# Splits first on VectorE, key magnitudes and the first key loads on ScalarE, smaller key loads, value rows scaled with their copy

## The chip, the core and the metric

One core of a Trainium2 chip runs the whole program. The metric is the device time of one execution in microseconds; the median of several is compared.

## What is computed

One transformer layer on 1024 tokens of width 128. The reference, cut to what matters here:

```python
qkv = (x @ w_qkv.T).reshape(B, N, 3, H, D).transpose(2, 0, 3, 1, 4)     # x is layer-normed; H = 16, D = 8
extra_k, extra_v = (kv[0], kv[1])                                        # from ctx_2048: 6404 rows of 2 x 128
k = jnp.concatenate([extra_k, k], axis=2)
v = jnp.concatenate([extra_v, v], axis=2)
attn = jnp.einsum('bhnd,bhmd->bhnm', q * scale, k)
attn = jax.nn.softmax(attn, axis=-1)
out = jnp.einsum('bhnm,bhmd->bhnd', attn, v)
...
x = x + tanh(g_xattn) * (out @ w_proj.T + b_proj)
x = x + tanh(g_ffn) * top1_mixture_of_8_experts(layernorm(x))
```

Each of 16 heads attends from 1024 queries to 7428 keys (1024 of its own and 6404 of the context). The second half, the experts, is not touched by the change.

## The kernel before, in words

**Keys and queries in parts.** A float32 q or k is kept as three bf16 parts whose sum is the float32 value. The parts are stacked on the partitions (48 rows of a head: six products of parts, 8 dims each), with three more rows that hold the bound below, so that one bf16 matmul over 51 partitions gives float32 scores. A split of a block of 512 columns goes through four places: part 1 is a copy to bf16 (`part1`, L1023, ScalarE), the rest is the difference (`split_early`, L1256, VectorE), part 2 is a copy of the rest (L1042, ScalarE), part 3 the difference again (`part3`, L595, GpSimd). The blocks are numbered by `ORDER` (L379): 0 and 1 are q, 2 and 3 are the kernel's own keys (tiles 0 to 7, a tile is 128 keys), and 4 to 16 are context keys, four tiles each from tile 8 on, turned by TensorE (`context_block`, L688). Blocks 0 to 7 are split ahead of attention (`EARLY_BLOCKS`), blocks 8 to 16 within it by `split_block` (L1171) on VectorE and GpSimd, at steps 0, 4, 8, 17, 28, 39, 50, 61 and 72 (`BLOCK_STEPS`).

**Through DRAM.** The three parts of a block lie in one of four slots. SP writes them to `k_parts` or `q_parts` (`write_parts`, L454, L460), and loads them again in stacked form (`load_queries` L419, `load_keys` L410 with its DMA at L417, always 12 DMAs). For head group 0 the keys come in chunks, `K_CUTS = (0, 8, 24, 32, 40, 48, 56, 59)` in tiles; chunk 0 needs blocks 2 and 3, chunk 1 (tiles 8 to 23) blocks 4 to 7, and so on. `load_chunk` (L462) waits until these writes have landed. SP's order is written out by hand (L475 to L520), and SP waits in place for each part 3.

**The bound.** Softmax needs no running maximum, as an upper bound on each score is subtracted in the matmul: |q| summed per head, times the largest |k|. For the largest |k|, VectorE reduces the raw context keys `ctx_k` (five stages of 10 tiles, `largest`, L1250, L1253), the tail of 4 keys (L1280) and then the six columns (L1282); TensorE turns the result (L893), VectorE takes the maximum (L1289 to L1291), TensorE multiplies with |q| (L898), and VectorE splits the negated bound in three (L1294 to L1298). SP writes it to `bound_rows` (L484) and loads it as the last three rows of the queries (L489). The first scores wait for it (`bound_in`, L908).

**Ahead of attention** TensorE runs 12 matmuls of 128x128 to warm up (`WARM_FIRST`, L865), the projections, and 16 more once the last early rest is there (`rest_done`, L902, matmuls at L905).

**Attention** is 8 units (4 groups of 4 heads, 2 halves of the queries). A unit has 117 pairs of score banks; TensorE writes two banks (L717) and ScalarE takes exp of 128x1024 (L1006): this is a step. Of the pairs 8 (unit 0) or 12 go to VectorE instead, which computes exp as a polynomial (`take` to `scale`, L1124 to L1169). The products with the value rows (L774) follow some steps later. Unit 0's polynomial pairs are scored at steps 12, 23, 34, 45 and on; their products (`poly_values`, L800) come in twos, the first at step 45, the second at 67, the third at 88. Since the polynomial's result lacks a factor, the value rows of these pairs are scaled on GpSimd (`scale_values`, L610, 12 a group).

**Values.** SP loads context values in seven stages of 8 tiles into a ring of three (`load_values`, L468, L473), GpSimd copies each into the resident tile (`keep_values`, L604, L607). GpSimd's order is also by hand: parts 3 of blocks 0 to 7, a few memsets, parts 3 and copies in turn, and only behind the seventh copy the 12 scalings (L639 to L642); the first `poly_values` of a group waits for all 12:

```python
                if base == 0 and d == POLY_FIRST[u] and u % 2 == 0:
                    pe.wait_ge(v_scaled, POLY_MAX * (g + 1))
```

The last part of the value ring serves as the fourth buffer of the polynomial, so `take` of its fourth pair, at step 45, waits for the seventh copy (L1127).

## Time and profile before

| | us |
|---|---|
| median of 3 runs | 939.43 (938.38 to 939.87) |
| the profiled execution | 938.58 |
| its span | 936.7 |
| TensorE matmuls busy | 860.5 (92%) |
| ScalarE busy | 814.6 (87%) |
| VectorE busy | 783.2 (84%) |
| GpSimd busy | 85.3 (9%) |
| mean granted clock of TensorE | 0.96 |

The span is what the profiler recorded from the first to the last instruction; the time of the execution holds 1.9 us more. Attention fills the span from 48 to about 845 us. In the page's 40 slices (23.4 us each) TensorE is at 9 tenths from the fifth to the 36th, and the first four slices show lower shares. A timeline row has a start, the time to the end of the last of its instructions, engine, line, operation, what it writes and reads, and how many instructions were merged; in brackets the idle time before it and what ended it. SPq is SP's queue of DMA issues: the time of such a row is that of the issue and not that of the transfer.

### The profile page before, as it was taken

Reading aid. Unit: us, or ns where it says so; the run is one execution under the profiler, and the core shown is the slowest. Engines: PE = TensorE matmul, PEld = TensorE weight load, DVE = VectorE, ACT = ScalarE, POOL = GpSimd, SP = SyncE. Lnnn points to the kernel's source line nnn. Section 1 sums busy time; section 2 is a strip of 40 time slices with the busy share of each in tenths; the row PEclk is TensorE's granted clock in tenths of the full one; section 3 lists DMA queues with packets and bytes.
Section 4 is the critical chain, followed back from the end, with each engine's and each line's share of the span. In section 5 each row is a group of like instructions: output and inputs, shape, how many; then the busy total and the mean of one; then the engine's idle time right before and its main releaser. Section 6 shows DMA issues by size and latency. Waiting matters only on the chain.

```text
span 936.7 us, 16510 instructions
## 1 busy us (share of the span) xinstructions
PE 860.5 (92%) x6226; PEld 217.6 (23%) x6226; DVE 783.2 (84%) x982; ACT 814.6 (87%) x941; POOL 85.3 (9%) x117
## 2 busy tenths in 40 slices
PE   6388899999999999999999999999999999996677
PEld 5221111111111111111111111111111111125366
DVE  7559688899989998999899998999899989943445
ACT  3289799999999999999999999999999999980233
POOL 1233255000000000000000000000000000000325
PEclk9599899999999999999999999999999999996679
DMA  7564125520054000000440000000000000006130
GB/s 186 168 154 143 59 66 84 99 79 1 11 62 55 2 1 1 2 1 1 56 70 2 1 1 1 1 1 1 1 1 2 1 1 2 1 1 188 57 98 17
DMA packets 38697, 39.28 MB, mean 42 GB/s; under 512 B 4922, under 2 KB 34525, under 8 KB 38036
## 3 DMA queue, kind: packets, MB, share of 16 engines
q1 hardware_dynamic: 37748, 36.57, 17.4%
q0 software_dynamic: 864, 1.59, 0.5%
q8 instruction: 52, 0.85, 0.4%
q14 instruction: 33, 0.27, 0.1%
HBM read 27.47 MB, written 10.77 MB: 41 GB/s over the span
## 4 chain that ended last, share of the span: by engine, by line
PE 73%; ACT 11%; issue 5%; DVE 4%; DMA 3%; POOL 2%; SPq 2%; POOLq 0%; ACTq 0%; DVEq 0%
PE O L774 37%; PE S L717 23%; ACT work L1006 11%; PE O L717 4%; PE S L972 2%; PE S L981 1%; PE O L819 1%; SPq L417 1%; PE O L849 1%; DVE work L1253 1%; DMA work<-in_ctx_dram 1%; POOL slot_rows L679 1%; DMA k_parts<-work 1%; POOL work L601 1%; PE S L905 1%
## 5 line engine op out<-in xcount | busy, mean ns | idle before, releaser
L1006 ACT ACTIVATE work<-S 128x1024 f32<-128x1024 f32 x844 | 776.5, 1101 | 19.8 <-PE S L717 18.7
L774 PE MATMUL O<-work,vres 128*9 128x512 f32 x3432 | 457.9, 597 | 0.0
L717 PE MATMUL S<-qst,kst 51*128 51x512 bf16 x1672 | 307.0, 386 | 17.8 <-issue 2.2
L717 PEld LDWEIGHTS S<-qst,kst 51*128 51x128 bf16 x1672 | 73.7, 93 | 482.2 <-ACT work L1006 474.5
L1131 DVE TENSOR_SCALAR scratch<-O 128x512 int32<-128x512 f32 x138 | 95.2, 690 | 32.0 <-PE O L717 28.7
L1153 DVE SCALAR_TENSOR_TENSOR scratch<-scratch 128x1024 f32<-128x1024 f32 x92 | 114.0, 1240 | 0.0
L1158 DVE SCALAR_TENSOR_TENSOR scratch<-scratch 128x1024 f32<-128x1024 f32 x92 | 111.9, 1217 | 0.0
L1163 DVE SCALAR_TENSOR_TENSOR scratch<-scratch 128x1024 f32<-128x1024 f32 x92 | 111.9, 1216 | 0.0
L1169 DVE SCALAR_TENSOR_TENSOR scratch<-scratch 128x1024 f32<-128x1024 f32 x69 | 84.1, 1219 | 0.0
L774 PEld LDWEIGHTS O<-work,vres 128*9 128x9 f32 x3432 | 53.8, 88 | 120.5 <-issue 90.7
L717 PE MATMUL O<-qst,kst 51*128 51x512 bf16 x184 | 69.7, 379 | 1.0 <-DVE rest L1179 1.0
L664 POOL PARTITION_ALL_REDUCE lall<-lneg x1 | 0.4, 380 | 694.6 <-DVE lneg L1307 694.6
L1131 DVE TENSOR_SCALAR work<-O 128x512 int32<-128x512 f32 x46 | 31.8, 690 | 33.2 <-PE O L717 30.7
L774 PE MATMUL O<-scratch,vres 128*9 128x512 f32 x264 | 46.4, 606 | 4.0 <-POOL vpoly L616 4.0
L1070 ACT ACTIVATE kst<-S,b_now 128x128 f32<-128x128 f32 x60 | 17.1, 368 | 37.8 <-PE S L972 37.8
L1146 DVE TENSOR_SCALAR scratch<-scratch 128x1024 int32<-128x1024 int32 x69 | 49.2, 714 | 0.0
L1139 DVE TENSOR_SCALAR scratch<-scratch 128x1024 int32<-128x1024 int32 x69 | 47.6, 690 | 0.0
L1169 DVE SCALAR_TENSOR_TENSOR work<-scratch,work 128x1024 f32<-128x1024 f32 x23 | 28.1, 1220 | 0.0
L1114 DVE RECIPROCAL rest<-O 128x512 f32<-128x512 f32 x8 | 26.8, 3348 | 0.0
L601 POOL TENSOR_TENSOR work<-rest,work 128x512 bf16<-128x512 f32 (+1 forms) x17 | 20.2, 1193 | 59.7 <-DVE work L1181 38.3
L616 POOL TENSOR_SCALAR vres<-vres 128x18 f32<-128x18 f32 x44 | 22.6, 596 | 0.1
L683 POOL DMA_INDIRECT out_dram<-vres x15 | 19.3, 1287 | 25.2 <-DVE vres L1439 20.2
(175 smaller groups left out, 419.6 us busy)
## 6 DMA issues: line engine op xcount, KB each, us to landing
kst<-k_parts SPq DMA_DIRECT2D x36, 236.0 KB
k_parts<-work SPq DMA_DIRECT2D x14, 384.0 KB, 3.7
kst<-in_L_ffn_w_dram SPq DMA_DIRECT2D x16, 256.0 KB, 4.8
kst<-in_ctx_dram SPq DMA_DIRECT2D x5, 640.0 KB, 8.0
work<-in_ctx_dram SPq DMA_DIRECT2D x6, 512.0 KB, 5.9
slot_rows<-blank SPq DMA_DIRECT2D x15, 129.0 KB, 7.6
vres<-slot_rows SPq DMA_DIRECT2D x5, 387.0 KB, 5.2
kst<-k_parts SPq DMA_DIRECT2D x60, 32.0 KB
```

The lines of the kernel that those rows point to most:

```text
L601: nc.gpsimd.tensor_tensor(part_slots[n % 4][:, 2, 0:w], rest[:, n % 2, 0:w], part_slots[n % 4][:, 1, 0:w], ALU.subtract).then_inc(part3_do ...
L717: return nc.tensor.matmul(S[:, bank, :] if bank < S_SLOTS * TAKE else O[:, 1, :], kst[r, 2 * (g % 2) + j // 2, t * P:(t + 1) * P], qst[r, ...
L774: return nc.tensor.matmul(O[32 * j:32 * j + D + 1, 0, :], v, p, start=start, stop=stop, tile_position=(0, 32 * j))
L1006: nc.scalar.activation(probs[:, p0:p0 + count, :], S[:, s0:s0 + count, :], ACT.Exp).then_inc(exp_done, 1)
L1114: nc.vector.reciprocal(linv[:, u % 2, :], O[:, 1, :]).then_inc(linv_done, 1)
L1131: nc.vector.tensor_scalar(ybuf[d % Y_SLOTS][:, i, :].bitcast(I32), O[:, 1, :], LOG2E * 2.0 ** 23, -2.0 ** 30, ALU.mult, ALU.max).then_inc( ...
L1139: nc.vector.tensor_scalar(wbuf[d % 2].bitcast(I32), ybuf[d % Y_SLOTS].bitcast(I32), FRACTION, ONE, ALU.bitwise_and, ALU.bitwise_or).then_i ...
L1146: nc.vector.tensor_scalar(y, y, EXPONENT, HALF_RANGE, ALU.bitwise_and, ALU.bitwise_xor).then_inc(power_done, 1)
L1153: nc.vector.scalar_tensor_tensor(out=hbuf[d % 2], in0=w, scalar=B3, in1=w, op0=ALU.add, op1=ALU.mult).then_inc(horner, 1)
L1158: nc.vector.scalar_tensor_tensor(out=h, in0=h, scalar=B2, in1=wbuf[d % 2], op0=ALU.add, op1=ALU.mult).then_inc(horner, 1)
L1163: nc.vector.scalar_tensor_tensor(out=h, in0=h, scalar=B1, in1=wbuf[d % 2], op0=ALU.add, op1=ALU.mult).then_inc(horner, 1)
L1169: nc.vector.scalar_tensor_tensor(out=y, in0=hbuf[d % 2], scalar=B0, in1=y, op0=ALU.add, op1=ALU.mult).then_inc(poly_done, 1)
```

## The change

VectorE does one stage of key magnitudes (stage 1) and then the four splits of q and k one after the other. ScalarE takes the magnitudes of stages 0, 2, 3 and 4 with `Abs` into buffers, and VectorE takes their maxima elementwise, then reduces. ScalarE also issues the 12 loads of key chunk 0, between `part1(4)` and `part1(5)`. Chunk 1 is cut into two of 8 tiles. SP sends the bound's parts ahead of `write_parts(4)`, value load 0 ahead of the bound's loads, and the later values, writes and chunks in another order. GpSimd scales the rows of a value stage right behind its copy, and TensorE waits in unit 0 for the two rows that a product needs. The first warm-up has 7 matmuls instead of 12.

```diff
-WARM_FIRST = 12
+WARM_FIRST = 7
...
-        kcol = part_of(work[:, :], 4 * BANK, CT // STAGE + 1, C)
+        ABS_STAGES = (0, 2, 3, 4)
+        kmags = [part_of(scratch[:, :], n * STAGE * C, STAGE, C) for n in range(2)]
+        kmags += [part_of(work[:, :], 4 * BANK + n * STAGE * C, STAGE, C) for n in range(2)]
+        kfew = part_of(work[:, :], 9 * BANK, STAGE // 2 + 2, C)
...
-        K_CUTS = (0, 8, 24, 32, 40, 48, 56, NT)
+        K_CUTS = (0, 8, 16, 24, 32, 40, 48, 56, NT)
...
             load_queries(sp, 0, 2, q_first_in)
-            load_chunk(0, (2, 3))
-            write_parts(4)
             sp.wait_ge(bound_parts, 1)
             for j in range(4):
                 sp.dma_start(mp[:, :, QUARTER * j:QUARTER * (j + 1)].rearrange("i h k -> h i k"),
                              mparts[32 * j:32 * j + HEADS, :, :]).then_inc(mp_out, 16)
+            write_parts(4)
             write_parts(5)
+            load_values(0)
             sp.wait_ge(mp_out, 64)
             for par in range(2):
                 sp.dma_start(qst[64 * par + SHIFT:64 * par + ROWS, :, :],
                              mp.rearrange("i (w a) k -> a i w k", a=2)[par]).then_inc(bound_in, 16)
             write_parts(6)
             write_parts(7)
-            load_values(0)
-            load_chunk(1, (4, 5, 6, 7))
+            load_chunk(sp, 1, (4, 5))
             load_values(1)
+            load_chunk(sp, 2, (6, 7))
             load_values(2)
             write_parts(8)
             write_parts(9)
-            load_chunk(2, (8, 9))
             load_values(3)
+            load_chunk(sp, 3, (8, 9))
+            load_values(4)
             write_parts(10)
-            load_values(4)
-            write_parts(11)
-            load_chunk(3, (10, 11))
             load_values(5)
             load_values(6)
+            write_parts(11)
+            load_chunk(sp, 4, (10, 11))
             write_parts(12)
...
+            pool.wait_ge(v_self_out, 2)
+
+            def keep_and_scale(i):
+
+                keep_values(i)
+                pool.wait_ge(values_done, i + 1)
+                for n in range(POLY_MAX):
+                    if max(POLY_AT[-1][n] // 2 - TT, 0) // V_STAGE == i:
+                        scale_values(0, n)
+
+            keep_and_scale(0)
             part3(8)
-            keep_values(0)
+            keep_and_scale(1)
             part3(9)
-            keep_values(1)
+            keep_and_scale(2)
             part3(10)
-            keep_values(2)
-            keep_values(3)
+            keep_and_scale(3)
+            keep_and_scale(4)
             part3(11)
-            keep_values(4)
-            keep_values(5)
-            part3(12)
-            keep_values(6)
-            pool.wait_ge(values_done, V_STAGES)
-            pool.wait_ge(v_self_out, 2)
-            for i in range(POLY_MAX):
-                scale_values(0, i)
-            for n in range(13, BLOCKS):
+            keep_and_scale(5)
+            keep_and_scale(6)
+            for n in range(12, BLOCKS):
                 part3(n)
...
-                if base == 0 and d == POLY_FIRST[u] and u % 2 == 0:
+                if base == 0 and u == 0:
+                    pe.wait_ge(v_scaled, d + 2)
+                if base == 0 and d == POLY_FIRST[u] and u:
                     pe.wait_ge(v_scaled, POLY_MAX * (g + 1))
...
+            def magnitudes(n):
+
+                act.wait_ge(ctx_keys_in[ABS_STAGES[n]], 16)
+                nc.scalar.activation(kmags[n], stage_keys(ABS_STAGES[n]), ACT.Abs).then_inc(ctx_abs, 1)
+
+            magnitudes(0)
             for half in range(2):
                 act.wait_ge(transposed, 2 + half)
...
             part1(0)
-            for n in range(EARLY_BLOCKS):
+            for n in range(4):
+                if n + 1 < 4:
+                    part1(n + 1)
+                part2(n)
+            for i in range(1, len(ABS_STAGES)):
+                magnitudes(i)
+            part1(4)
+            load_chunk(nc.scalar, 0, (2, 3))
+            for n in range(4, EARLY_BLOCKS):
                 if n + 1 < EARLY_BLOCKS:
                     part1(n + 1)
-                act.wait_ge(rest_done, n + 1)
-                nc.scalar.activation(part_slots[n % 4][:, 1, 0:width(n)], rest[:, n % 2, 0:width(n)], ACT.Copy).then_inc(part2_done, 1)
+                part2(n)
...
-            largest(0)
+            dve.wait_ge(ctx_keys_in[1], 16)
+            nc.vector.tensor_reduce(kfew[:, STAGE // 2, :], stage_keys(1).rearrange("p t c -> p c t"), axis=AX.X, op=ALU.max,
+                                    apply_absolute_value=True).then_inc(ctx_few, 1)
             split_early(0)
-            largest(1)
             split_early(1)
+            split_early(2)
+            split_early(3)
             dve.wait_ge(q_scaled, 2)
             nc.vector.tensor_scalar(qabs.bitcast(I32), qsc[:, :].bitcast(I32), MAGNITUDE, 0, ALU.bitwise_and, ALU.bitwise_or).then_inc(qabs_done, 1)
-            largest(2)
-            split_early(2)
-            largest(3)
-            split_early(3)
-            largest(4)
             dve.wait_ge(tail_in, 32)
...
+            for n in range(1, len(ABS_STAGES)):
+                dve.wait_ge(ctx_abs, n + 1)
+                if n > 1:
+                    dve.wait_ge(ctx_column, n - 1)
+                nc.vector.tensor_tensor(kmags[0], kmags[0], kmags[n], ALU.max).then_inc(ctx_column, 1)
+            dve.wait_ge(ctx_column, len(ABS_STAGES) - 1)
+            nc.vector.tensor_tensor(kfew[:, 0:STAGE // 2, :], kmags[0][:, 0:STAGE // 2, :], kmags[0][:, STAGE // 2:STAGE, :],
+                                    ALU.max).then_inc(ctx_few, 1)
+            dve.wait_ge(ctx_few, 3)
+            nc.vector.tensor_reduce(kcmax, kfew[:, :, :].rearrange("p i c -> p c i"), axis=AX.X, op=ALU.max).then_inc(ctx_largest, 1)
```

## Rows read from the trace of the kernel before

**Rows 1.** The page's costliest groups.
```profile
L1006 ACT ACTIVATE work<-S 128x1024 f32<-128x1024 f32 x844 | 776.5, 1101 | 19.8 <-PE S L717 18.7
...
L1163 DVE SCALAR_TENSOR_TENSOR scratch<-scratch 128x1024 f32<-128x1024 f32 x92 | 111.9, 1216 | 0.0
```

**Rows 2.** Timeline of ScalarE, 40 to 165 us: the exps.
```profile
48.57 12.94 ACT L1006 ACTIVATE work<-S 128x1024 f32<-128x1024 f32 x14 [6.49 <-PE S L717]
...
64.81 18.68 ACT L1006 ACTIVATE work<-S 128x1024 f32<-128x1024 f32 x20 [1.77 <-PE S L717]
83.98 10.19 ACT L1006 ACTIVATE work<-S 128x1024 f32<-128x1024 f32 x11 [0.49 <-PE S L717]
...
105.88 56.16 ACT L1006 ACTIVATE work<-S 128x1024 f32<-128x1024 f32 x61 [0.16 <-PE S L717]
```

**Rows 3.** Timeline of TensorE, 0 to 100 us.
```profile
6.24 4.80 PE L866 MATMUL O<-ident 128*128 128x128 f32 x24
...
39.96 5.98 PE L905 MATMUL S<-ident 128*128 128x128 f32 x32 [6.53 <-DVE rest L1264]
48.14 0.39 PE L717 MATMUL S<-qst,kst 51*128 51x512 bf16 x2 [2.20 <-issue]
...
61.40 0.51 PE L717 MATMUL S<-qst,kst 51*128 51x512 bf16 x2 [1.59 <-DMA kst<-k_parts]
...
82.21 0.37 PE L717 MATMUL O<-qst,kst 51*128 51x512 bf16 x1 [1.02 <-DVE rest L1179]
...
96.59 1.90 PE L774 MATMUL O<-scratch,vres 128*9 128x512 f32 x8 [4.01 <-POOL vpoly L616]
```

**Rows 4.** Busy us of PE, PEld, DVE, ACT, POOL; PEclk, DMA share, GB/s.
```profile
62.00:63.00 1.00, 1.00 (x5) 0.13 (x8) 0.62 (x1) 0.99 (x1) 0.58 (x1) 0.50 1.11 366
```

**Rows 5.** Timeline of VectorE, 0 to 95 us.
```profile
10.11 2.37 DVE L1253 TENSOR_REDUCE work<-kst 128x128 f32<-128x1280 f32 x1
...
29.03 1.44 DVE L1282 TENSOR_REDUCE work<-work 128x128 f32<-128x768 f32 x1
...
35.08 0.42 DVE L1298 TENSOR_TENSOR work<-work 128x256 bf16<-128x256 f32 x1
...
78.56 2.17 DVE L1153 SCALAR_TENSOR_TENSOR scratch<-scratch 128x1024 f32<-128x1024 f32 x1
```

**Rows 6.** SP's issues; last, the line of all key loads to 110 us.
```profile
22.33 1.81 SPq L460 DMA_DIRECT2D q_parts<-work  x1
...
34.01 5.00 SPq L417 DMA_DIRECT2D kst<-k_parts  x12
...
42.58 1.47 SPq L489 DMA_DIRECT2D qst<-bound_rows  x2
...
45.09 0.55 SPq L473 DMA_DIRECT2D work<-in_ctx_dram  x1
...
L417 SPq DMA_DIRECT2D kst<-k_parts x60: 264/298/1549, 34.0 to 103.9; - x60
```

**Rows 7.** Timeline of ScalarE, 0 to 30 us.
```profile
0.72 1.28 ACT L1011 ACT_TABLE_LOAD   x1 [0.72 <-PEq L1465]
...
26.57 0.60 ACT L1035 ACTIVATE work<-S 128x512 bf16<-128x512 f32 x1 [4.21 <-DMA q_parts<-work]
```

**Rows 8.** The line of the key stages (L442), from issue to landing.
```profile
DMA to landing us min/median/max: 6.3/8.0/8.7
```

**Rows 9.** Timeline of GpSimd, 0 to 100 us.
```profile
27.76 1.15 POOL L601 TENSOR_TENSOR work<-rest,work 128x512 bf16<-128x512 f32 x1 [4.17 <-ACT work L1042]
...
76.01 2.08 POOL L607 COPY vres<-work 128x1024 f32<-128x1024 f32 x1 [9.54 <-DMA work<-in_ctx_dram]
...
92.79 2.85 POOL L616 TENSOR_SCALAR vres<-vres 128x18 f32<-128x18 f32 x8
```

**Rows 10.** The page's DMA issues: KB each, median us to landing.
```profile
k_parts<-work SPq DMA_DIRECT2D x14, 384.0 KB, 3.7
...
work<-in_ctx_dram SPq DMA_DIRECT2D x6, 512.0 KB, 5.9
```

More of the change, by code:

```diff
@@ L287, in program @@
         ctx_column = sem("ctx_column")
+        ctx_few = sem("ctx_few")
+        ctx_abs = sem("ctx_abs")
         largest_turned = sem("largest_turned")
@@ L393, in outs, with stage_keys @@
             return 16 * (n // 4)
+        def stage_keys(i):
+            return ctx_k[:, i * STAGE:(i + 1) * STAGE, :]
         def value_tiles(i):
@@ L408, in stacks_in, with load_keys @@
             return 16 * K_LOADS * number
-        def load_keys(sp, group, k0, k1, loaded):
+        def load_keys(queue, group, k0, k1, loaded):
             b = 2 * (group % 2)
@@ L416, in load_keys @@
                     r = 64 * par + D * slot
-                    sp.dma_start(kst[r:r + D, b:b + 2, k0:k1], heads).then_inc(loaded, 16)
+                    queue.dma_start(kst[r:r + D, b:b + 2, k0:k1], heads).then_inc(loaded, 16)
         def load_queries(sp, w0, w1, loaded):
@@ L425, in load_queries, with load_chunk @@
                     sp.dma_start(qst[r:r + D, w0:w1, :], heads).then_inc(loaded, 16)
+        def load_chunk(queue, c, blocks):
+            for n in blocks:
+                queue.wait_ge(parts_out[n % 4], outs(n) + 16)
+            load_keys(queue, 0, K_CUTS[c] * P, K_CUTS[c + 1] * P, k_chunk_in[c])
         def load_ones(sp, b):
@@ L460, in write_parts @@
                 sp.dma_start(dst[:, :, k0:k0 + w], part_slots[n % 4][:, :, 0:w]).then_inc(parts_out[n % 4], 16)
-            def load_chunk(c, blocks):
-                for n in blocks:
-                    sp.wait_ge(parts_out[n % 4], outs(n) + 16)
-                load_keys(sp, 0, K_CUTS[c] * P, K_CUTS[c + 1] * P, k_chunk_in[c])
             def load_values(i):
@@ L513, in _ @@
             write_parts(13)
-            load_chunk(4, (12, 13))
+            load_chunk(sp, 5, (12, 13))
             write_parts(14)
             write_parts(15)
-            load_chunk(5, (14, 15))
+            load_chunk(sp, 6, (14, 15))
             write_parts(16)
-            load_chunk(6, (16,))
+            load_chunk(sp, 7, (16,))
             load_queries(sp, 2, PAIRS, q_rest_in)
@@ L1035, in part1, with part2 @@
                 nc.scalar.activation(part_slots[n % 4][:, 0, 0:width(n)], src, ACT.Copy).then_inc(part1_done, 1)
+            def part2(n):
+                act.wait_ge(rest_done, n + 1)
+                nc.scalar.activation(part_slots[n % 4][:, 1, 0:width(n)], rest[:, n % 2, 0:width(n)], ACT.Copy).then_inc(part2_done, 1)
             part1(0)
-            for n in range(EARLY_BLOCKS):
+            for n in range(4):
[7 more added lines that the diff above has]
+            for n in range(4, EARLY_BLOCKS):
                 if n + 1 < EARLY_BLOCKS:
                     part1(n + 1)
-                act.wait_ge(rest_done, n + 1)
-                nc.scalar.activation(part_slots[n % 4][:, 1, 0:width(n)], rest[:, n % 2, 0:width(n)], ACT.Copy).then_inc(part2_done, 1)
+                part2(n)
             act.wait_ge(small_in, SMALL)
@@ L1266, in split_early @@
                     nc.vector.tensor_reduce(kabs[:, i:i + 1], src, axis=AX.X, op=ALU.max, apply_absolute_value=True).then_inc(k_largest, 1)
-            largest(0)
+            dve.wait_ge(ctx_keys_in[1], 16)
+            nc.vector.tensor_reduce(kfew[:, STAGE // 2, :], stage_keys(1).rearrange("p t c -> p c t"), axis=AX.X, op=ALU.max,
+                                    apply_absolute_value=True).then_inc(ctx_few, 1)
             split_early(0)
-            largest(1)
             split_early(1)
+            split_early(2)
+            split_early(3)
             dve.wait_ge(q_scaled, 2)
             nc.vector.tensor_scalar(qabs.bitcast(I32), qsc[:, :].bitcast(I32), MAGNITUDE, 0, ALU.bitwise_and, ALU.bitwise_or).then_inc(qabs_done, 1)
-            largest(2)
-            split_early(2)
-            largest(3)
-            split_early(3)
-            largest(4)
-            dve.wait_ge(tail_in, 32)
-            nc.vector.tensor_scalar(kcol[:, CT // STAGE, :].bitcast(I32), tail[:, :].bitcast(I32), MAGNITUDE, 0, ALU.bitwise_and, ALU.bitwise_or).then_inc(ctx_column, 1)
-            dve.wait_ge(ctx_column, CT // STAGE + 1)
-            nc.vector.tensor_reduce(kcmax, kcol[:, :, :].rearrange("p i c -> p c i"), axis=AX.X, op=ALU.max).then_inc(ctx_largest, 1)
+            dve.wait_ge(tail_in, 32)
+            nc.vector.tensor_scalar(kfew[:, STAGE // 2 + 1, :].bitcast(I32), tail[:, :].bitcast(I32), MAGNITUDE, 0,
+                                    ALU.bitwise_and, ALU.bitwise_or).then_inc(ctx_few, 1)
+            for n in range(1, len(ABS_STAGES)):
[8 more added lines that the diff above has]
+            nc.vector.tensor_reduce(kcmax, kfew[:, :, :].rearrange("p i c -> p c i"), axis=AX.X, op=ALU.max).then_inc(ctx_largest, 1)
             dve.wait_ge(v_self, 1)
```

8 lines of the change are left out of this document (2 added, 6 removed).

## The prediction

> **What bounds the kernel now.** I read the page's costliest groups first: the 844 exps of ScalarE at L1006 lead, 776.5 us [rows 1]. Then the timeline of ScalarE: in steady attention 61 exps take 56.16 us, 0.92 us each, with no idle time, so a late start is never made good [rows 2]. The change touches nothing of that. It can only move the start of attention and take away holes near it; so I read next, engine by engine, the timeline of the first 110 us.
>
> The first exp begins at 48.57. Ahead of the stall there are 46 (14, one at 62.01, 20 and 11), which should need 46 x 0.93 = 42.8 us and end at 91.4; they end at 94.17. Five more should take 4.65, to 98.8; the exp after them begins at 105.88 [rows 2]. TensorE's timeline names the holes [rows 3]: at 61.40 it has waited 1.59 us for keys (the load of tiles 8 to 23), at 82.21 1.02 us for a split on VectorE, at 96.59 4.01 us for GpSimd's scaled value rows. Behind the first of them the granted clock stands at 0.50 [rows 4], the lower of its two levels (1.2 and 2.4 GHz), and the value matmuls at 96.59 show the same level. Ahead of attention the chain runs through VectorE: reductions of 128x1280 at 2.3 us between the splits, then the bound [rows 5], the last four splits, the warm-up matmuls (39.96 to 45.94), and a wait until 48.14 [rows 3] for the bound's rows, whose loads were issued by 44.05 [rows 6].
>
> **Part 1: the bound and the first splits.** VectorE keeps one of five key reductions (4 x 2.3 = 9.2 us less) and gets three maxima of 128x1280, one of 128x640, and a last reduction over 896 elements, not 768. No such maximum is in the trace. The nearest row is the two-tensor form of 128x1024, 1.22 us [rows 1]; in proportion 1.5 us thrice and 0.8, from above 2.17 as beside GpSimd [rows 5]. The reduction goes from 1.44 to 1.7. ScalarE gets four magnitudes of 128x1280. An exp of 128x1024 takes 1.10 us [rows 1], so 1.3 us each. Nearest bounds: 1.1 from below, and 2.6 from above if each had a table load of 1.28 us ahead of it [rows 7]. I take 1.3 and no load, since Copy ran under the table loaded for Sqrt without one.
>
> The Trainium skill, "ScalarE: Activation LUTs", section "Table sets: the hidden batching unit", says that cheap functions, abs among them, are in every set. By it the load costs nothing; no row here has an Abs.
>
> Walk. Seven warm-up matmuls instead of twelve (24 passes in 4.80 us [rows 3]) end 2 us sooner, at 9.1. The first key stage, issued at 2.17, lands at the earliest 6.3 us later [rows 8], so ScalarE's first magnitudes run from 8.5 to 9.9 and push the first copy of xT to 9.9. The q and k blocks then pass ScalarE, VectorE and GpSimd (1.15 us for a third part [rows 9]), and the third parts end at about 15.9, 17.0, 18.5 and 19.8. The other magnitudes fill ScalarE to 22.5. VectorE does |q| and the tail to 20.3, the maxima to 24.6, the small one to 25.4 and the reduction to 27.1, where it ended at 30.5. From there to the bound's last part it is 5.0 us (30.47 to 35.50 [rows 5]): 32.1.
>
> **Part 2: the queues.** SP is held by earlier transfers until 22.33, which the change doesn't touch, and with its first write until 24.1 [rows 6]. All four writes are ready by then, so the last is issued by 25.6 and lands 3.7 us later [rows 10], at 29.3. ScalarE's part1(4) waits for the first of them until 26.57 as before [rows 7]. Chunk 0's 12 loads took SP 5.00 us, 34.01 to 39.01 [rows 6]; now ScalarE issues them, from 29.4. What an issue costs ScalarE is not in the trace; the bounds are SP's 0.34 us (median 0.30 and the gap) and its slowest, 1.55. I take 0.42, 5.0 in all, for these very loads cost SP that. Queued behind them on ScalarE are part1(5) and all later early splits, and GpSimd, SP and the warm-up behind those. ScalarE is free at 34.4; part1(5) and part2(4) take 1.2, third parts 4 and 5 end at 36.9 and 38.0 [rows 9], the last difference at 38.7, and the warm-up of 5.98 us at 44.7. SP has the bound's parts out by 34.1, but write(4) and write(5) now stand ahead of the loads of the bound: 38.0, 0.4 for the write, 0.55 for value load 0, 1.47 for the loads [rows 6]: 40.4. From the end of that issue to the first scores it was 4.1 us (44.05 to 48.14), which makes 44.5 to 44.7. Both chains meet at about 44.8, not 48.14: **3.3 us** gained. If either end of a bound holds, issues at 0.34 or first loads held up by the values in front, it is 4.3 or 2.0.
>
> The Trainium skill, "DMA: Bandwidth & Descriptors", section "Issuing engines are not separate DMA queues", speaks against this part: issuing from two engines saves only the sequencer's time to issue. By it the move can't give more than the 5.0 us of issue.
>
> **Part 3: smaller loads.** Tiles 8 to 15 need blocks 4 and 5 alone. Write(5) lands at 42.1, 12 loads of 0.34 us end at 46.2, and step 14 comes at 44.8 + 13.0 = 57.8: the wait goes, and the half clock behind it. Price, from the exps: the sixteenth begins at 64.81 and was due at 48.57 + 15 x 0.93 = 62.5, **2.3 us**. Chunk 2 is issued by 50.9 for step 28 at 70.8. The 12 extra loads hold SP for 4 us, and the writes and values queued behind them have over 10 us to spare before their steps.
>
> **Part 4: value rows.** Step 45 waited until seven value stages were copied and twelve rows scaled (8 of them in 2.85 us from 92.79 [rows 9]). It now needs two rows of stage 0, whose load is issued at 38.6 and lands 5.9 us later [rows 10]: scaled by 47, needed at 86.7. The hole goes whole, 105.88 - 98.8 = **7.0 us**, its half clock with it. What is late next: VectorE's fourth poly block (step 45 too) waits for all seven stages. The last value loads land by 71 and are copied by 75. Costed at nothing: 12 scalings of 0.36 us, covered by waits of GpSimd for values, 9.54 us ahead of one stage alone [rows 9]; without the cover 4.3 us, or 7.7 if stretched as VectorE's rows are. Those stretched rows (1.22 us became 2.17 beside GpSimd's copy [rows 5]) are also why the split was late at 82.21. That hole cost the exps 0.5 us (20 from 64.81 end at 83.49, the next begins at 83.98), and GpSimd's copies still run there, so I take **0.3 us**.
>
> **Sum.** 3.3 + 2.3 + 7.0 + 0.3 = 12.9. The profiled execution took 938.58 (span 936.7 and 1.9 around it): 925.7. The median of the runs is 939.43, 0.85 above it; for the median I forecast 926.5.
>
> **Rivals.** *A. The start hardly moves*: both queues issuing at once hold each other up, or the bound's rows land later behind 1.3 MB of parts and values. For it: single issues of SP reached 1.55 us. Against: the median is 0.30. Up to 3.3 us are lost: 927.5 to 929.8; 18%.
> *B. A new hole in the first 50 steps*: GpSimd's scalings and copies stretch VectorE, whose poly block (four two-tensor steps of 1.22 us, four shorter ones) and split fill about 9 us of each 10.2, and TensorE waits for a product. For it the stretched rows, against it that over 1 us of slack stands in each period and only 12 short instructions are added. 2 to 6 us with a half-clock stretch: 928.5 to 932.5; 14%.
> The Trainium skill, "SBUF — State Buffer", section "Who interferes with whom", says that one of VectorE and GpSimd blocks fully while the other holds their shared ports. The stretched rows agree with it in sign.
> *C. Slower*: ScalarE's 12 issues cost 1.55 us each, as SP's slowest did: 18.6 us for 5.0. All behind them is 13.6 later, which eats the 12.9: 940 or more with a clock lost. It decides from 1.5 us an issue; 3%.
> *D. The clock*: with five warm-up matmuls fewer, or a pause at the start, the first scores run at 1.2 GHz; 3.4 us at half speed, as behind 61.40, are 1.7 us: 928.2; 7%.
> *E. The change doesn't do what it says*: the scaled rows gate step 45 all the same, by a later stage, and the hole stays in part: 930 to 934; 3%.
> My forecast keeps 55%, its own range 924 to 928.5.
>
> **How the numbers follow.** The forecast, A, D and a good half of B lie under 931. The lowest case, issues at 0.34, magnitudes at 1.1, no hole at the split and 0.85 us less in the median, gives 923.5 or so. So 923.5 to 931 leaves out C, E and the rest of B. A measurement of this kernel can tell about 0.2%, 1.9 us, from no change. Of the named cases only C doesn't clear it; E could reach it if the later stage is the seventh, and so can a mechanism that I don't see: faster 0.94, within it 0.03, slower 0.03.
>
> **What would show it.** In the profile after: ScalarE's 12 issues within 29 to 35; its last early splits before 39; first scores at 44.8, with the warm-up's end and the bound's landing within 1 us of each other; no wait of TensorE for keys near 58 or for GpSimd near 87; granted clock 1.00 from the first scores on; exp 52 beginning at 93. I am wrong if the first exp comes after 47, if a wait over 1 us stands between steps 12 and 50, or if the steady 0.92 us changes.

## The result and the profile after

The changed kernel takes 925.13 us, the median of 4 runs (924.44 to 926.73); the kernel before took 938.90 beside it (4 runs, 937.18 to 939.87). The ratio is 0.9858, with a 95% interval of 0.9837 to 0.9878: 13.8 us faster. The profiled executions are 924.44 and 938.58, with spans of 922.6 and 936.7.

To see where the 14.1 us between the two spans came from, I put the starts of the exps beside each other, counted from the trace of ScalarE. Since an exp takes the same in both, each start tells what has been gained up to it.

```
start (us) of exp     1       10      16      46      52      61      301     844    span
before              48.57   56.73   64.81   93.06  105.88  114.03  335.77  837.79  936.7
after               44.95   53.38   58.82   86.99   93.03  101.18  323.20  825.48  922.6
difference           3.62    3.35    5.99    6.07   12.85   12.85   12.57   12.31   14.1
```

Three steps carry it: 3.6 us at the first exp, 2.6 between the tenth and the sixteenth, 6.8 between the forty-sixth and the fifty-second. Over the next 730 us it changes by 0.5. The last 1.8 us lie behind the last exp, in code that is the same in both (98.9 and 97.1 us, counted from the start of the last exp); below is why I don't credit it to the change.

The page of the kernel after, its span, clock, chain by engine, exps and key-part loads:

```profile
span 922.6 us, 16517 instructions
...
PEclk9599999999999999999999999999999999996779
...
PE 75%; ACT 12%; issue 5%; SPq 2%; DVE 2%; DMA 1%; POOL 1%; ACTq 1%; POOLq 0%; DVEq 0%
...
L1021 ACT ACTIVATE work<-S 128x1024 f32<-128x1024 f32 x844 | 776.1, 1097 | 9.9 <-PE S L730 8.8
```

The exps cost what they did (776.1 against 776.5 [rows 1]); their idle time fell from 19.8 us to 9.9. Of the other 4.2 us, 2.0 lie ahead of the first exp (3.6 sooner, less the 1.6 of it that is idle time of the exps: 6.49 before [rows 2], 4.84 in the rows below) and 1.8 behind the last.

TensorE after, 0 to 100 us. These answer to [rows 3]:

```profile
6.35 3.19 PE L881 MATMUL O<-ident 128*128 128x128 f32 x14
...
29.52 1.06 PE L913 MATMUL S<-work,blk_k 128*16 128x256 f32 x8 [1.32 <-DVE blk_k L1325]
37.99 6.60 PE L920 MATMUL S<-ident 128*128 128x128 f32 x32 [7.41 <-DVE rest L1291]
44.52 0.39 PE L730 MATMUL S<-qst,kst 51*128 51x512 bf16 x2
...
76.13 0.37 PE L730 MATMUL O<-qst,kst 51*128 51x512 bf16 x1 [1.12 <-DVE rest L1212]
...
86.42 1.05 PE L787 MATMUL O<-scratch,vres 128*9 128x512 f32 x8
```

The first scores follow the warm-up without a pause, at 44.52 and not 48.14. There is no row with a wait for keys, and the first polynomial product, which had waited 4.01 us for GpSimd, runs at 86.42 at full speed (1.05 for what took 1.90). The wait for a split is still there: 1.12 us, 1.02 before. It costs more than the gap that the exps' rows show: from the 35th exp to the next it takes 1.86 us, where most take 0.91 (1.69 before).

ScalarE after:

```profile
8.11 1.27 ACT L1038 ACTIVATE scratch<-kst 128x1280 f32<-128x1280 f32 x1 [0.53 <-DMA kst<-in_ctx_dram]
...
29.08 4.50 ACTq L425 DMA_DIRECT2D kst<-k_parts  x12
33.68 0.60 ACT L1057 ACTIVATE work<-S 128x512 bf16<-128x512 f32 x1 [7.56 <-issue]
...
44.95 32.37 ACT L1021 ACTIVATE work<-S 128x1024 f32<-128x1024 f32 x35 [4.84 <-PE S L730]
77.90 11.11 ACT L1021 ACTIVATE work<-S 128x1024 f32<-128x1024 f32 x12 [0.58 <-PE S L730]
```

The magnitude takes 1.27 us and has no table load ahead of it (the idle time there is a wait for a DMA). The 12 issues take 4.50 us, 0.375 each; they stand as a row of ScalarE's own queue (ACTq), and the split behind them starts as they end. Before there were holes after 14, 15, 35 and 46 exps [rows 2]; now 35 run on end.

VectorE after, the bound and the late stretch; [rows 5] answer to them:

```profile
20.39 1.48 DVE L1311 TENSOR_TENSOR scratch<-scratch 128x1280 f32<-128x1280 f32 x1
21.98 3.09 DVE L1311 TENSOR_TENSOR scratch<-scratch,work 128x1280 f32<-128x1280 f32 x2
25.10 0.82 DVE L1313 TENSOR_TENSOR work<-scratch 128x640 f32<-128x640 f32 x1
25.95 1.66 DVE L1316 TENSOR_REDUCE work<-work 128x128 f32<-128x896 f32 x1
...
32.22 0.43 DVE L1332 TENSOR_TENSOR work<-work 128x256 bf16<-128x256 f32 x1
...
37.24 0.69 DVE L1291 TENSOR_TENSOR rest<-S,work 128x512 f32<-128x512 f32 x1 [0.42 <-POOL work L609]
...
71.03 1.65 DVE L1179 TENSOR_SCALAR scratch<-scratch 128x1024 int32<-128x1024 int32 x1
...
72.60 2.06 DVE L1186 SCALAR_TENSOR_TENSOR scratch<-scratch 128x1024 f32<-128x1024 f32 x1
```

GpSimd after, beside the last two of these rows:

```profile
70.06 2.07 POOL L609 TENSOR_TENSOR work<-rest,work 128x512 bf16<-128x512 f32 x1
72.07 1.50 POOL L615 COPY vres<-work 128x1024 f32<-128x1024 f32 x1
```

SP after, its share of the two chains that meet at the first scores:

```profile
21.82 1.80 SPq L474 DMA_DIRECT2D q_parts<-work  x2
...
32.67 1.71 SPq L490 DMA_DIRECT2D bound_rows<-work  x4
...
38.16 1.47 SPq L497 DMA_DIRECT2D qst<-bound_rows  x2
```

The bound's loads are issued by 39.63, and their semaphore tells of the landing at 44.19; the warm-up ended at 44.59. The two chains do meet, within 0.4 us.

### The profile page after: what moved, and what is told of

Same layout as the page of the kernel before. It is cut to its first block, busy times and chain, and to the rows that moved or that the text cites. A ratio compares the mean times of both kernels' runs of the same rounds, so it can differ in the third digit from the quotient of the medians.

```text
span 922.6 us, 16517 instructions
## 1 busy us (share of the span) xinstructions
PE 855.9 (93%) x6216; PEld 216.6 (23%) x6216; DVE 779.1 (84%) x982; ACT 819.0 (89%) x945; POOL 84.8 (9%) x117
## 3 DMA queue, kind: packets, MB, share of 16 engines
q0 software_dynamic: 864, 1.59, 0.5%
## 4 chain that ended last, share of the span: by engine, by line
PE 75%; ACT 12%; issue 5%; SPq 2%; DVE 2%; DMA 1%; POOL 1%; ACTq 1%; POOLq 0%; DVEq 0%
PE O L787 39%; PE S L730 25%; ACT work L1021 11%; PE O L730 4%; PE S L987 2%; PE S L996 1%; SPq L456 1%; PE O L834 1%; PE O L864 1%; POOL slot_rows L692 1%; PE S L920 1%; DMA k_parts<-work 1%; ACTq L425 0%; PE O L710 0%; SPq L446 0%
## 5 line engine op out<-in xcount | busy, mean ns | idle before, releaser
L1021 ACT ACTIVATE work<-S 128x1024 f32<-128x1024 f32 x844 | 776.1, 1097 | 9.9 <-PE S L730 8.8
L987 PE MATMUL S<-kst 128*128 128x128 f32 x120 | 18.4, 301 | 3.4 <-issue 2.5
```

The costliest lines, as they stand in the source:

```text
L987: last = nc.tensor.matmul(S[:, b % 2, f * P:(f + 1) * P], w_now[:, b % W_RING, f * P:(f + 1) * P], xgT[:, b // SET % 2, b % SET * P:(b % S ...
L1021: nc.scalar.activation(probs[:, p0:p0 + count, :], S[:, s0:s0 + count, :], ACT.Exp).then_inc(exp_done, 1)
```

## The experiments

All kernels but e5 are the changed kernel with one edit; lines starting with - and + are the edit. "After" is the changed kernel's profiled execution. A time without a range is that of one execution. The start of attention differs by up to 1 us between executions of the same kernel, and most of that stands already at SP's first write: after it came at 21.82 and the first scores at 44.52, in e12 at 22.61 and 45.45. Counted from that write the first scores come 22.70 and 22.84 us later, and so I give this distance too where a run has to be read closer than 1 us.

**e1: the first key loads back on SP.**

```diff
             load_queries(sp, 0, 2, q_first_in)
+            load_chunk(sp, 0, (2, 3))
             sp.wait_ge(bound_parts, 1)
...
-            load_chunk(nc.scalar, 0, (2, 3))
```

> The changed kernel with one thing undone: SyncE issues the 12 loads of key chunk 0 behind the query loads, and ScalarE none. Theory 1 (two chains meet at the start of attention, and either alone would hold it): ScalarE is free at 26, the last early split ends near 36.6 and the warm-up near 43.2, earlier than now; but SyncE is held to about 35.5 by the loads, sends the bound's parts by 37.2 and the bound's loads by 40.1, 0.5 later than now, and the bound lands 4.5 us behind: first scores at 44.7, against 44.52. So no difference, within 0.6 us. Theory 2 (as my prediction's rival of the shared queue has it, read the other way: the move took 5.0 us out of the critical queue): first scores 3 to 5 us later, at 47.5 to 49.5, and about 928 to 930 us.

One execution: 928.97 us, span 927.1, 4.5 more than after. TensorE and SP of e1:

```profile
37.41 6.02 PE L921 MATMUL S<-ident 128*128 128x128 f32 x32 [6.52 <-DVE rest L1291]
47.27 0.61 PE L731 MATMUL S<-qst,kst 51*128 51x512 bf16 x2 [3.84 <-issue]
```

```profile
32.28 4.03 SPq L425 DMA_DIRECT2D kst<-k_parts  x12
36.35 1.71 SPq L491 DMA_DIRECT2D bound_rows<-work  x4
...
40.88 1.47 SPq L498 DMA_DIRECT2D qst<-bound_rows  x2
```

The windows of e1 (busy us of PE, PEld, DVE, ACT, POOL; then the granted clock of TensorE, DMA share, GB/s):

```profile
48.00:49.00 1.00, 1.00 (x6) 0.66 (x7) 0.00 (x0) 0.94 (x1) 0.00 (x0) 0.50 0.41 125
...
56.00:57.00 1.00, 1.00 (x9) 0.26 (x6) 0.00 (x0) 0.40 (x2) 0.42 (x1) 1.00 0.95 229
```

The theory that it would make no difference fell. The key loads hold SP for 4 us, the writes of the bound's parts come at 36.35 and not 32.67, and the bound's loads 2.7 later. The warm-up starts 0.6 us sooner, as ScalarE is free, so TensorE stands still for 3.84 us. The first exp starts at 47.92, 2.97 later than after, and 2.0 later than in e12; from SP's first write (22.25) to the first scores it is 25.02 us, 2.2 to 2.3 more than in those two. Then the clock is at 0.50 from 45.4 for 10.2 us: the sixteenth exp comes 16.4 us after the first, 13.9 in after, another 2.6 lost. Of these 5.5 us one comes back by exp 37, since e1 has no wait for a split at that place; the rest, 4.5, stays in the span. Against the span of e12 (923.7) it is 3.4.

**e2: scaling late again, with the new order of the loads.** All twelve scalings stand behind the seventh copy, and TensorE waits for all, as before the change.

```diff
-            keep_and_scale(5)
-            keep_and_scale(6)
+            keep_values(5)
+            keep_values(6)
+            pool.wait_ge(values_done, V_STAGES)
+            for n in range(POLY_MAX):
+                scale_values(0, n)
...
-                if base == 0 and u == 0:
-                    pe.wait_ge(v_scaled, d + 2)
-                if base == 0 and d == POLY_FIRST[u] and u:
+                if base == 0 and d == POLY_FIRST[u] and u % 2 == 0:
```

> The changed kernel, but GpSimd scales the 12 rows only behind the seventh copy, and TensorE waits at step 45 for all 12. Theory 1 (the hole of 7 us was made by late value loads, and the new order of the queues alone takes it away): the seventh copy ends at 75 now, the scalings by 80, and step 45 comes at 86: no hole, the time as the changed kernel's 925.1 within 1.5 us. Theory 2 (my prediction's part 4: scaling with the copy is what takes the hole away): 6.8 us slower, 932, with TensorE waiting some 4 us for GpSimd at step 45.

Measured: 926.19 us (4 runs, 925.06 to 926.99), ratio 0.9864 (0.9835 to 0.9892), not to be told from the changed kernel. GpSimd of e2:

```profile
72.70 2.84 POOL L615 COPY vres<-work 128x1024 f32<-128x1024 f32 x2
...
75.65 2.89 POOL L624 TENSOR_SCALAR vres<-vres 128x18 f32<-128x18 f32 x8
78.50 1.95 POOL L624 TENSOR_SCALAR vpoly<-vres 128x18 f32<-128x18 f32 x4
```

The seventh value stage is copied by 75.5 us and the last row scaled by 80.5, while step 45 comes at 90. There is no hole; from exp 46 to 52 it takes 6.04 us, exactly as after. So the scaling at each copy isn't what removed it. With the rest of the change in place, the value loads, put earlier in SP's order, are enough (e6 takes just them away).

**e3: tiles 8 to 23 in one load again.** `K_CUTS = (0, 8, 24, 32, 40, 48, 56, NT)` and `load_chunk(sp, 1, (4, 5, 6, 7))`.

> The changed kernel, but tiles 8 to 23 are one chunk again, loaded when blocks 4 to 7 are written. Theory 1 (the cut of the chunk is what takes the wait at step 14 away): the write of block 7 lands at 46.4, the 12 loads of 64 KB are issued by 50.5 and land some 7.7 us later, near 58, as they did before; step 14 comes at 56: TensorE waits 1.5 to 2.5 us for keys, the clock falls once more, and the exps lose 2 to 3 us. Theory 2 (the earlier start and writes alone made the keys come in time): no wait over 0.5 us near 56, the time of the changed kernel.

One execution: 927.8 us, span 926.0. TensorE of e3:

```profile
59.55 0.39 PE L729 MATMUL S<-qst,kst 51*128 51x512 bf16 x2 [3.01 <-DMA kst<-k_parts]
...
60.08 1.71 PE L786 MATMUL O<-work,vres 128*9 128x512 f32 x8
```

From the tenth exp to the sixteenth it takes 8.87 us, and 5.44 after: the hole is back and costs 3.4 us, with the clock at half for 3.4 us behind it. It is larger than before the change (2.6), for the first scores come 3.4 us sooner than before (44.70), and the scores that wait for these keys only 1.9 sooner (59.55 and not 61.40).

**e4: all five key reductions on VectorE again,** each placed before or between the splits, no magnitudes on ScalarE.

```diff
-            magnitudes(0)
...
-            for n in range(1, len(ABS_STAGES)):
-                dve.wait_ge(ctx_abs, n + 1)
...
+            largest(0)
...
+            largest(1)
...
+            largest(2)
             split_early(2)
+            largest(3)
             split_early(3)
+            largest(4)
```

> The changed kernel, but VectorE reduces all five stages of key magnitudes between its splits as before, and ScalarE takes none; ScalarE still issues chunk 0. Theory 1 (the splits' order matters because ScalarE's loads wait for the fourth write): the fourth third part ends at 28.9 as before, its write lands at 32.6, ScalarE issues until 37.2, the last split ends near 41.4 and the warm-up near 48: first scores at 48, 3.5 us later than now, 928.6 us. Theory 2 (slack in the queues covers it, as SyncE was held to 24 anyway): under 1 us later.

Measured: 926.59 us (4 runs, 924.80 to 926.96), ratio 0.9866 (0.9837 to 0.9894). VectorE of e4, and the row of before that answers to the first:

```profile
26.27 0.20 DVE L1310 TENSOR_SCALAR work<-tail 128x128 int32<-128x128 int32 x1
...
32.56 0.43 DVE L1328 TENSOR_TENSOR work<-work 128x256 bf16<-128x256 f32 x1
```

```profile
27.82 1.17 DVE L1280 TENSOR_SCALAR work<-tail 128x128 int32<-128x128 int32 x1
```

The bound's last part starts at 32.56, 0.3 after that of the changed kernel; the first scores at 46.20, behind a pause of 1.05. Of these 1.7 us, 1.3 is SP's own first write, at 23.11 and not 21.82. I had expected a fourth third part near 28.9, as before; in e4 it began at 24.26, because that delay came from the order on ScalarE, where part2(3) stood behind part1(4), and part1(4) waited for a transfer until 26.57 [rows 7]. What VectorE is spared is worth 0.4 us or less. Nor is it the new order of VectorE's splits, as e4 has the old one there. Of the 2.5 us by which e4's bound is sooner than before (35.08 [rows 5]), 1.6 stand already at VectorE's first split (13.04, and 14.62 before), which follows the first warm-up; e8 bears that out. Another 1.0 is the magnitude of the tail, 0.20 us and not 1.17: before, it ran beside GpSimd's fourth third part (27.76 [rows 9]). In the changed kernel it takes 1.18 again, beside a third part, so there 1.0 of what VectorE is spared is lost.

**e5: the kernel before, with only the scaling moved** to each copy, and TensorE waiting for row d + 2 (the reverse of the diff of e2).

> The kernel before, with one thing of the change: GpSimd scales the rows right behind each copy, and TensorE waits for two rows at a time in unit 0. SyncE's order is that of before. Theory 1 (either of the two, earlier value loads or scaling with the copy, takes the hole of 7 us away alone): the seventh copy still ends near 92.7, but step 45 at 92.2 finds its two rows scaled; only VectorE's fourth block waits for the copy, under 1 us. Exps 46 to 52 take 6.1 to 6.8 us, not 12.8, so 6 us less than before: 932.5, ratio 0.9935. Theory 2 (the seventh copy gates step 45 through VectorE's buffer all the same): less than 2 us gained, ratio over 0.998.

Measured: 934.98 us (10 runs, 929.55 to 938.32), ratio 0.9962 (0.9939 to 0.9985). TensorE of e5:

```profile
92.06 1.05 PE L780 MATMUL O<-scratch,vres 128*9 128x512 f32 x8
```

The first polynomial product waits for nothing. From exp 46 to 52 it takes 7.1 us, where before took 12.8 and after 6.0: all but 1.1 us of the hole is gone without any earlier load. The whole time gained only 3.5 us of the 5.7; in the profiled execution the first exp came 0.7 later than before, and 6.8 us at half clock began at 49.0.

**e6: value loads and scaling both late,** e2 with SP's order of before for the value stages.

> The changed kernel with both undone: the 12 rows are scaled behind the seventh copy and waited for together, and SyncE issues the value loads 0 to 6 at their places of before (behind the bound's loads and behind the key chunks). Theory 1 (the hole is there only if loads and scalings are both late): the last value loads are issued near 79 and land near 85, the scalings end near 91, step 45 comes at 86.5: TensorE waits 3 to 5 us for GpSimd and loses its clock; 6 us slower than the changed kernel, 931. Theory 2 (with the late scalings alone it cost nothing, so the hole is a matter of the start and the key chunks): no wait over 1 us at step 45, 925 to 927 us.

Measured: 930.75 us (5 runs, 929.88 to 931.32), ratio 0.9915 (0.9889 to 0.9942). TensorE, then GpSimd of e6:

```profile
91.28 1.90 PE L790 MATMUL O<-scratch,vres 128*9 128x512 f32 x8 [5.10 <-POOL vpoly L624]
```

```profile
86.00 1.38 POOL L615 COPY vres<-work 128x1024 f32<-128x1024 f32 x2 [10.65 <-DMA work<-in_ctx_dram]
87.47 2.85 POOL L624 TENSOR_SCALAR vres<-vres 128x18 f32<-128x18 f32 x8
```

The hole is back: 12.7 us from exp 46 to 52. Against e2, which differs in SP's order alone, the median is 4.6 us longer, against the changed kernel 5.6. e2, e5 and e6 together say that the hole needs both causes.

**e7: the same bytes of the first key loads in 24 issues of ScalarE.**

```diff
-            load_chunk(nc.scalar, 0, (2, 3))
+            load_keys(nc.scalar, 0, 0, 4 * P, k_chunk_in[0])
+            load_keys(nc.scalar, 0, 4 * P, 8 * P, k_chunk_in[0])
```

> The changed kernel, but ScalarE issues key chunk 0 as 24 loads of half the size instead of 12, same bytes. Theory 1 (the time at which ScalarE is through with its issues sets the warm-up, and so the start): ScalarE is through 4.2 us later, at 37.8, the last early split ends near 42, the warm-up near 48.5: first scores near 48.6, 4.1 us later than 44.5. Theory 2 (the bound's landing alone sets the start, the splits have slack): first scores under 1.5 us later; SyncE's write of block 5, which waits for the same splits, would have to be late without being missed.

One execution: 930.72 us, span 928.9. The 24 issues held ScalarE for 8.60 us, 0.36 each, and TensorE of e7 shows what that does:

```profile
42.54 5.96 PE L920 MATMUL S<-ident 128*128 128x128 f32 x32 [12.24 <-DVE rest L1294]
49.13 0.39 PE L730 MATMUL S<-qst,kst 51*128 51x512 bf16 x2 [0.62 <-issue]
```

The warm-up and the first scores move by 4.6 us: 4.1 of issues, and 0.5 because they began at 29.54 and not 29.08. What ScalarE issues here costs in full.

**e8: twelve first warm-up matmuls.** `WARM_FIRST = 12`.

> The changed kernel with 12 warm-up matmuls ahead of the projections instead of 7. Theory 1 (the early part has slack, as SyncE and ScalarE wait for the writes until 29): projections, splits and the bound's last part come 1.5 us later (bound at 34.1), SyncE's writes of q and k and ScalarE's issues as now; first scores at most 0.6 us later. Theory 2 (it is on the path): 1.5 us later or more. Granted clock over the projections 1.00 in both, so what the cut could lose in clock it does not.

One execution: 929.2 us, but 3.5 us of the distance lie behind the last exp (100.6 us there, 97.1 after), so the time doesn't price the edit. TensorE of e8:

```profile
31.24 1.05 PE L913 MATMUL S<-work,blk_k 128*16 128x256 f32 x8 [1.32 <-DVE blk_k L1325]
...
45.42 0.39 PE L730 MATMUL S<-qst,kst 51*128 51x512 bf16 x2 [1.37 <-issue]
```

The product that makes the bound comes at 31.24 and not 29.52, 1.7 us later: the five matmuls delay the projections, the splits and the bound in full. About half of that is covered, as SP had stood from 34.38 to 36.06 in after, waiting for a third part, and here doesn't. The first scores come 0.9 late, and 23.69 us after SP's first write, 0.9 to 1.0 more than in after and e12. So the shorter warm-up is worth about 0.9 us of the start in the changed kernel, read from one execution. The clock at the first scores is 1.00 with twelve as with seven.

**e9: the bound's loads ahead of parts 4 and 5 and value load 0 on SP.**

```diff
-            write_parts(4)
-            write_parts(5)
-            load_values(0)
             sp.wait_ge(mp_out, 64)
...
+            write_parts(4)
+            write_parts(5)
+            load_values(0)
```

> The changed kernel, but SyncE issues the two loads of the bound as soon as its parts have landed, ahead of the writes of blocks 4 and 5 and of value load 0. Theory 1 (two chains meet at 44.5: the bound's landing and the end of the warm-up): the bound's loads are issued by 37.6 instead of 39.6 and land by 42, and the first scores still wait for the warm-up's end: 44.3 to 44.8, nothing gained. Theory 2 (the bound's landing is the only thing that counts): first scores near 42.5.

One execution: 923.16 us, span 921.3. TensorE of e9:

```profile
37.98 5.78 PE L920 MATMUL S<-ident 128*128 128x128 f32 x32 [8.37 <-DVE rest L1291]
43.69 0.39 PE L730 MATMUL S<-qst,kst 51*128 51x512 bf16 x2
```

The bound's loads are issued by 37.62, 2.0 sooner, yet the first scores start at 43.69, right as the warm-up ends. So this chain alone is worth 0.8 us or less: the warm-up binds next. The wait for a split, 1.12 us in after, is not there, which gave another 1.0 us by exp 37.

**e10: the warm-up early,** after 6 splits and not 8.

```diff
-            pe.wait_ge(rest_done, EARLY_BLOCKS)
+            pe.wait_ge(rest_done, 6)
...
+            pe.wait_ge(rest_done, EARLY_BLOCKS)
```

> The changed kernel, but the warm-up matmuls wait for the first six early splits only (their bank is free then), and the scores for all eight. Theory 1: the warm-up runs from 35.1 to about 41.5, the first scores wait for the bound at 44.2 as now: 44.4. The pause of TensorE is then 2.5 to 3 us; the kernel before had one of 2.20 there, and a copy of it with the late scalings undone had 1.90 and then ran 6.8 us at half clock. So a clock of 0.50 over the first scores is possible, and would cost 2 to 3 us by exp 15. Theory 2 (the warm-up is the only thing that counts): first scores near 42.

One execution: 927.32 us, span 925.4. TensorE of e10, and two windows (granted clock third from the right):

```profile
35.63 5.84 PE L920 MATMUL S<-ident 128*128 128x128 f32 x32 [5.25 <-DVE rest L1292]
45.44 0.39 PE L730 MATMUL S<-qst,kst 51*128 51x512 bf16 x2 [3.97 <-DMA qst<-bound_rows]
```

```profile
47.00:48.00 1.00, 0.69 (x6) 0.15 (x4) 0.93 (x3) 1.00 (x2) 0.00 (x0) 0.50 0.45 123
...
56.00:57.00 1.00, 1.00 (x16) 0.21 (x12) 0.95 (x2) 0.50 (x2) 0.91 (x2) 1.00 1.08 380
```

Now the bound binds, the warm-up ends long before it, and TensorE's pause is 3.97 us; the clock is at half from 46.7 for 6.8 us. From exp 1 to 16 it takes 16.4 us, not 13.9. Done alone, this edit loses 2.5 us to the clock and gains nothing.

**e11: both, e9 and e10.**

> Both of the last two changes together. Theory 1: only together do they move the start: the bound lands by 42, the warm-up has ended by 41.7, first scores at 42 to 42.3, 2.2 to 2.5 us earlier than 44.5; with the clock at 1.00 the time is 922.8, ratio to the kernel before 0.983. Theory 2 (the clock: warm-up over earlier and any pause behind it drops the clock): start earlier, but exps 0 to 15 lose what was won, 925.

Measured: 922.18 us (5 runs, 920.62 to 922.79), ratio 0.9820 (0.9794 to 0.9846). TensorE of e11:

```profile
34.73 6.39 PE L920 MATMUL S<-ident 128*128 128x128 f32 x32 [4.30 <-DVE rest L1292]
41.46 0.39 PE L730 MATMUL S<-qst,kst 51*128 51x512 bf16 x2 [0.34 <-DMA qst<-bound_rows]
```

The two chains meet again, 3.1 us sooner, with a pause of only 0.34; the clock is 1.00 from there on. The faster start lasts: at the sixty-first exp it is 3.9 us ahead of after, 1.0 of it because the wait for a split isn't there.

**e12: the changed kernel once more,** beside e11.

> The changed kernel again, for the comparison with the one above on the same chip: 925 us, ratio 0.986, first scores at 44.0 to 45.5, no wait of TensorE over 1.3 us in steps 12 to 50, and about 97 us from the last exp to the end (96.1 to 100.6 in the runs so far, in code that the change doesn't touch).

Measured: 925.47 us (6 runs, 923.99 to 928.15), ratio 0.9855 (0.9829 to 0.9881); the kernel before took 938.61 (11 runs, 935.25 to 943.61). Not one run of e11 is as long as the shortest of these, so e11 beats both kernels, the changed one by 3.3 us. In e12's profiled execution SP's first write came at 22.61 and the first exp at 45.88, 0.9 later than in the same kernel's first profile: that is the scatter of the start.

## Why the prediction held, and where it did not

It said 926.5 (923.5 to 931); measured 925.13. Its sum was 12.9 us, to 925.7 for the profiled execution, which took 924.44.

- **What bounds it: right.** An exp's cost and the steady stretch did not change; the gain stands in three steps ahead of exp 52, and none in the 730 us after.
- **The start, 3.3: measured 3.6.** The walk holds row by row: ScalarE's issues 29.08 to 33.58 (29.4 to 34.4 predicted), the last difference ending at 37.9 (38.7), the bound's last part ending at 32.6 (32.1), its loads issued by 39.63 (40.4), both chains meeting at 44.2 to 44.6 (44.8). Small errors cancel in both: the loads were issued 0.8 us sooner and the scores came 4.9 behind them, not 4.1; the warm-up began 0.7 sooner and took 6.60, not 5.98. The unknown costs fell where I took them: a maximum of 128x1280 1.48 to 1.55 us (1.5), the small one 0.82 (0.8), the last reduction 1.66 (1.7), a magnitude 1.27 (1.3). The Trainium skill has abs in every table set ("ScalarE: Activation LUTs", section "Table sets: the hidden batching unit"); this trace agrees, no load stands ahead of the magnitudes. An issue on ScalarE took 0.375, not 0.42.
- **What made the start.** The total is right, its parts less so. The walk took 9.2 us off VectorE and put 5.6 back. e4 shows that all this is worth 0.4 us or less at the bound, and e8 that of the 2.9 us by which the bound comes sooner (35.08 to 32.22) the shorter warm-up makes 1.6 to 1.7. e1 prices the move of the loads to ScalarE: 2.0 to 3.0 us at the first exp. The Trainium skill says that issuing from a second engine saves only the time of the issue ("DMA: Bandwidth & Descriptors", section "Issuing engines are not separate DMA queues"); these first numbers agree, as they are below the 4.03 us that the issues held SP. But 2.6 us of clock come on top in e1, and the whole move is worth 3.4 to 4.5 of the span. I had looked for a clock lost as a risk of the change (rival D) and not asked what the clock would do without a part of it.
- **Smaller loads, 2.3: measured 2.6** (3.35 to 5.99 in the table). The price took 0.93 us for an exp where it is 0.91 from start to start. e3 gives 3.4 for this part undone alone, as attention starts sooner now.
- **The split, 0.3: not so.** The step that failed. I had counted on less wait at step 34 and named a wait over 1 us between steps 12 and 50 as a sign of being wrong. It is 1.12 us, and the 0.49 us gap of the exps became 0.58; from start to start the hole cost 0.8 us before and 0.95 after, so it was also priced too low. VectorE's rows ahead of it are still stretched, 1.65 us for an operation that takes 0.70 on the mean of its line, 2.06 for one of 1.23. This is rival B's mechanism, but below its 2 to 6 us and without the half clock. The runs together show it. Take the polynomial's rows of VectorE between its fourth and fifth split of attention and add up what they last beyond the usual 1.22 and 0.69 us: 1.80 us before, 1.94 in after, e4 and e12, 1.68 in e6, 2.26 in e8, 2.32 in e7, 2.83 in e2. TensorE's wait was 1.02, 1.12 (1.11 in e12), 0.84, 1.44, 1.50 and 2.01, each time 0.8 us less. Where the excess was 0.85 us or less (e1, e3, e5, e9, e10, e11), it waited 0.06 us at most. So the slack ahead of this split is 0.8 us, and the wait is what GpSimd's neighbouring work stretches VectorE's rows beyond it. In e9 and e11, where attention starts sooner and the values don't, GpSimd's copy of the next stage falls behind the split and only one row is stretched, by 0.85 us.
- **The value rows, 7.0: measured 6.8, but for a cause that I told by half.** I gave it to the scaling at each copy. e5 shows that this suffices; e2 shows that the earlier loads suffice without it. In the changed kernel neither is needed once the other is there. The size came out right because it is that of the hole and not of either cause. For scaling alone, from e2, the changed kernel gains nothing that can be measured.
- **The rest.** At exp 52 the gain is 12.85 us, at the last exp 12.31. The 1.8 us behind it can't be credited to the change: over the twelve executions of the experiments, whose code there is the same, that stretch took from 96.1 to 100.6 us, with stretches at half clock of differing length. The mean granted clock of the last 97 us was 0.80 after, and of the last 100 us 0.77 before.
- **The rivals.** A did not come: the two queues' issues didn't hold each other up (0.375 us each). C did not: an issue cost 0.375 us, a quarter of the 1.5 from which it decides. e7 shows that its mechanism is real: 12 more issues put the first scores back by 4.6 us in the whole, 4.1 of it by the issues. D did not: the clock is 1.00 from 43.8 us, ahead of the first scores, to 839. E did not.

Left open: why pauses of one length cost clock in some places and not in others; what sets the length of the half-clock stretches behind the last exp; and what holds SP until 22, which starts the whole walk and was not tried.

## To carry to other kernels

When a change removes a wait, list everything that the wait needed, and put back one thing at a time: here the hole had two causes, either cure was enough, and the change paid for both. Where two chains meet at the start of the long stage, shorten both: at the first scores, e9 alone was 0.8 us ahead of after, e10 alone 0.9 behind (and 2.5 more by the clock), and both together 3.1 ahead. Moving issues to another engine is worth the time that they stood ahead of the critical transfer, less what waits behind them in their new place, so put them on the queue whose next work has slack.

## What the runs showed of the hardware

The cost of a pause of TensorE depends on more than its length. A pause just ahead of the first scores was followed by the lower clock for 6.8 to 10.2 us when it was 3.84 (e1), 3.97 (e10) and 1.90 us long (e5); after 2.20 (before), 1.43 (e2), 1.37 (e8), 1.05 (e4) and none (after, e9) the clock stayed at 1.00. Within attention, pauses of 1.59 (before) and 3.01 us (e3), both for keys, were followed by 3.4 us at half clock, and so were 1.50 (e7) and 2.01 (e2) for a split and 5.10 (e6) for scaled rows; behind 4.01 (before) it was 6.8, and 1.44 (e8) and 1.12 us (after) cost no clock. The long stretches of e1 and e10 cost 2.6 and 2.5 us of exps.

Twelve issues on ScalarE's queue took 4.37 to 4.50 us in every run that had them, 24 took 8.60; the slowest single one, always the first, took 0.62 us, where SP's had reached 1.55 us [rows 6]. The bound's two loads, 1.47 us to issue, landed 4.6 us after that (39.63 to 44.19), and 3.3 us (e9) to 5.0 us (e4) in other runs. In after that latency, not the issue, is the longest step between the bound and the first scores.

VectorE's two-tensor rows of 128x1024, usually 1.22 us, took up to 2.18 beside GpSimd's work (e2). Between 45 and 110 us of the fourteen traces 72 of VectorE's rows of this width are stretched, and GpSimd works beside every one of them; 29 of its 194 two-tensor rows that are not stretched had GpSimd beside them too, for 0.3 us or more, so an overlap alone doesn't decide it. A magnitude of 128x128 took 1.17 us beside a third part and 0.20 without one.
